# Gathers of the first two sequences moved ahead of the last scan, in a state-space and mixture-of-experts block

### What does this kernel compute?

```python
def attn(x):                       # x: (8, 512, 128)
    xn = layernorm(x) * gamma + beta
    dt = softplus(xn @ W_dt.T + b_dt)
    A_bar = exp(dt[..., None] * A);  B_in = xn @ W_B.T;  C_in = xn @ W_C.T
    Bx = dt[..., None] * B_in[:, :, None, :] * xn[..., None]
    def step(h, a_t, bx_t, c_t):
        h = a_t * h + bx_t
        return h, einsum('bn,bdn->bd', c_t, h)
    return scan(step) + D_param * x

def ffn(x):
    w = softmax(x @ gate_w + gate_b)
    values, experts = top_k(w, 2)
    expert_out = relu(x @ w1[e] + b1[e]) @ w2[e] + b2[e]   # hidden width 512
    return sum over the two chosen experts of value * expert_out

x = x + layernorm(attn(layernorm(x)))
x = x + layernorm(ffn(layernorm(x)))
```

### What does the change do?

The first two sequences get a buffer of their own, `yg_own`, for their gathered rows (NYG was 0, now 2), so those 16 gathers no longer wait for the last `weigh`; the other gathers keep `c_rep`, from its start. The integer count in the routing (`cnt_i`) lies in PSUM instead of SBUF. ALONE goes from 45 to 50. All numbers of URGENCY are replaced by others, so the order of steps differs on every engine.

```diff
-ALONE = 45
+ALONE = 50
...
-NYG = 0
+NYG = 2
...
-URGENCY = {'add': (20.45, 1.2, -89.75, -70.2), ...
+URGENCY = {'add': (-13.7, 1.3, -38.85, -15.45), ...
...
-        cnt_i = sb("cnt_i", [P, E], I32)
...
+        yg_own = sb("yg_own", [P, NYG, TOPK * K, D])
...
+        cnt_i = small_ps[:, 24:24 + E].bitcast(I32)
...
         def yg(b):
 
+            if b < NYG:
+                return yg_own[:, b]
             i = b - NYG
             return c_rep[:].rearrange("p q n t -> p (q n t)")[:, i * TOPK * T:(i + 1) * TOPK * T].rearrange("p (r d) -> p r d", d=D)
...
-                nc.vector.tensor_scalar(cnt_i[:], by_expert(r_pos)[:, :, kk - 1], float(P - 1), None, ALU.add).then_inc(done, 1)
+                nc.vector.tensor_scalar(cnt_i, by_expert(r_pos)[:, :, kk - 1], float(P - 1), None, ALU.add).then_inc(done, 1)
                 dve.wait_ge(done, START_LINKS * g + 2)
-                nc.vector.tensor_scalar(til_i[:], cnt_i[:], 7, None, ALU.logical_shift_right).then_inc(done, 1)
+                nc.vector.tensor_scalar(til_i[:], cnt_i, 7, None, ALU.logical_shift_right).then_inc(done, 1)
```

More of the change, by code:

```diff
@@ L111 @@
 HOP = 0.18
-URGENCY = {'add': (20.45, 1.2, -89.75, -70.2), 'b_spread': (33.75, -92.8, 34.85, -44.65), 'channels': (23.2, 17.4, -37.9, -64.4), 'clear': 14.1, 'count': (-68.05, -79.5, -60.95, -89.45), 'decay': (-17.2, -56.95, 88.7, 444.85), 'delta': (52.2, 48.5, -65.05, 78.2), 'delta_first': 69.45, 'drive': (-6.15, -8.6, 108.8, 66.35), 'dt_add': (24.8, 24.45, -52.15, 49.8), 'dt_first': -47.2, 'gate_bias': (22.15, 44.95, -77.15, -6.5), 'gate_copy': (41.55, 103.5, 7.2, 74.5), 'gate_exp': (-20.65, -1.85, -69.1, 30.0), 'gate_logits': (22.9, -60.05, -41.9, 43.25), 'gate_turn': (-45.5, -24.45, -59.5, -55.75), 'gather': (68.05, 74.3, 6.35, 96.9), 'gx': (7.45, 14.45, 18.4, -43.45), 'id_set': (-48.25, -35.35, -57.9, 57.95), 'id_shift': (-49.15, 74.2, -52.75, -122.55), 'mix': (-76.1, 0.3, -6.0, 56.35), 'mix_scale': (14.55, -49.4, -62.85, 27.7), 'mix_shift': (-37.55, 24.35, -36.45, -98.4), 'norm': (0.15, -12.35, -16.65, 70.65), 'norm_first': -71.8, 'norm_u': (-18.3, -35.35, 15.65, -66.8), 'reduce': (-53.45, -62.65, 35.35, 19.5), 'result': (-30.55, -51.45, -5.7, 27.4), 'rows': (-62.65, -57.9, 31.85, -44.8), 'rows_out': (-64.35, 62.1, 3.7, 67.75), 'scales_all': 64.2, 'scan': (-15.5, 58.3, -7.6, -12.3), 'scatter': (16.45, 30.8, -84.5, -65.65), 'second': (-19.65, -21.85, -41.15, -88.5), 'shift_all': -50.6, 'skip_copy': (62.6, 37.65, 1.8, -63.6), 'slots': (-63.9, -42.95, -43.5, -12.35), 'softmax': (-68.05, 25.6, 46.45, -19.75), 'softplus': (-21.85, 27.05, 31.8, -45.65), 'spread': (24.3, -19.3, 37.1, 66.3), 'starts': (-56.35, -43.9, -98.4, 0.55), 'states': (-66.95, -62.35, 39.2, -74.3), 'stats': (-22.45, -32.65, 7.25, -70.25), 'store': (-45.25, -51.05, 36.45, 54.35), 'tile_copy': (-98.35, 60.5, -87.4, -99.9), 'tile_down': (327.75, 227.2, -63.9, 55.2), 'tile_ids': (13.05, -84.55, -36.6, 91.85), 'tile_keep': (15.55, -71.1, 38.7, 25.65), 'tile_load': (54.4, -35.65, -31.9, -50.3), 'tile_pick': (-32.35, -51.25, 4.45, -3.5), 'tile_relu': (81.75, -42.4, -25.55, -89.05), 'tile_send': (20.15, -8.65, -80.85, -33.8), 'tile_store': (110.5, -12.35, 51.45, -16.4), 'tile_sum': (-89.05, -60.7, -45.75, -77.4), 'tile_turn': (39.35, 13.0, 91.6, -23.25), 'tile_up': (-31.15, -22.45, -6.7, -15.5), 'tile_weights': (21.1, -2.3, -78.05, 2.8), 'turn': (84.75, -76.0, -36.45, -64.7), 'turn_u': (-50.25, 51.35, -80.85, 24.35), 'weigh': (41.15, 11.85, -2.45, 7.85), 'weights_2': 14.1, 'x1': (-26.8, 33.45, -65.2, -49.9), 'x1_scale': (-0.4, -72.25, 41.65, 18.95), 'x2': (-26.45, -86.9, 73.75, -11.9), 'y_scale': (-60.55, -40.35, 3.6, -65.45), 'y_shift': 38.75, 'y_stats': (-71.1, 48.05, 101.0, -87.4), 'yg_load': (39.55, -60.7, 68.85, 12.1)}
@@ new lines @@
+URGENCY = {'add': (-13.7, 1.3, -38.85, -15.45), 'b_spread': (68.25, 65.35, 27.1, 50.6), 'channels': (40.7, -85.05, 33.65, -71.15), 'clear': 60.9, 'count': (53.4, 65.55, -68.05, 7.75), 'decay': (11.6, 52.7, 59.4, 339.5), 'delta': (-24.2, -45.15, 41.35, 3.65), 'delta_first': 22.5, 'drive': (75.55, 49.75, 65.0, 11.05), 'dt_add': (45.85, 76.85, -11.55, -43.9), 'dt_first': 5.5, 'gate_bias': (-35.35, -43.85, -1.9, 72.55), 'gate_copy': (9.15, -4.2, 13.6, 5.65), 'gate_exp': (-38.7, 34.1, 31.45, 70.8), 'gate_logits': (-23.65, -93.15, -22.6, -57.1), 'gate_turn': (72.55, -68.65, -30.1, 21.1), 'gather': (26.75, -68.65, 52.0, 76.2), 'gx': (-52.9, -37.1, -24.2, -7.6), 'id_set': (65.5, 38.4, 55.25, -46.75), 'id_shift': (-1.85, -22.85, 77.3, -47.6), 'mix': (-16.0, 5.25, 14.2, 2.55), 'mix_scale': (61.05, -58.95, 62.05, 6.0), 'mix_shift': (-1.2, 46.15, 39.8, 73.8), 'norm': (49.3, 17.05, -5.75, 51.55), 'norm_first': -37.85, 'norm_u': (-30.85, 42.5, 42.15, -38.85), 'reduce': (7.5, -65.75, 89.75, 70.75), 'result': (6.0, -89.4, -66.05, -39.95), 'rows': (11.8, 52.6, 56.2, 33.25), 'rows_out': (7.05, -52.95, 1.1, 2.4), 'scales_all': -66.9, 'scan': (-33.6, -32.1, 65.25, 75.45), 'scatter': (32.15, 32.15, -26.2, -88.2), 'second': (-53.4, -10.9, 51.25, 38.85), 'shift_all': -88.5, 'skip_copy': (24.35, 54.3, -40.7, -36.25), 'slots': (-54.7, 79.25, -40.2, -67.1), 'softmax': (-52.2, 56.1, 55.35, 31.95), 'softplus': (-46.8, -10.4, 46.9, -52.95), 'spread': (56.1, 21.3, -47.4, -14.0), 'starts': (63.35, -74.45, 46.1, 41.4), 'states': (-21.45, -21.6, -46.15, 29.45), 'stats': (88.85, 21.3, 71.05, 45.45), 'store': (5.0, -52.95, 50.8, 45.85), 'tile_copy': (48.95, -70.45, 42.65, 24.05), 'tile_down': (87.0, 106.85, -7.65, -22.45), 'tile_ids': (45.75, 68.05, -14.15, 26.25), 'tile_keep': (-39.15, -29.15, 58.3, -9.0), 'tile_load': (-47.2, 13.6, -18.35, 13.1), 'tile_pick': (35.8, 259.3, -39.3, -36.85), 'tile_relu': (30.55, 22.5, 87.15, 72.45), 'tile_send': (43.5, -46.0, -14.15, -18.0), 'tile_store': (2.7, 5.5, -38.2, -4.3), 'tile_sum': (56.1, -47.55, 38.05, 44.05), 'tile_turn': (96.4, 47.65, 84.15, -17.2), 'tile_up': (45.35, -24.2, 88.45, 54.65), 'tile_weights': (-44.0, 13.6, -70.45, -72.45), 'turn': (-28.45, 66.8, -4.15, 20.65), 'turn_u': (-10.0, -12.8, 39.5, 74.7), 'weigh': (59.35, -52.2, 40.45, -4.6), 'weights_2': 57.8, 'x1': (23.7, 58.3, -1.45, 69.6), 'x1_scale': (-76.4, -17.4, 68.5, -174.2), 'x2': (39.15, 15.8, -44.65, -52.85), 'y_scale': (0.65, -21.85, 53.95, 40.85), 'y_shift': -70.15, 'y_stats': (-41.3, -14.7, -49.0, 30.75), 'yg_load': (41.5, -0.45, -17.5, 65.0)}
```

### What does the profiler show before the change?

The page is one execution under the profiler, slowest core; times in us unless marked ns, Lnnn a source line. Parts: engine busy times, 40 slices in busy tenths (PEclk is TensorE's granted clock), DMA queues, the critical chain, the costliest instruction groups (busy, mean ns, idle before and its releaser), DMA issues.

```text
span 445.0 us, 10015 instructions
## 1 busy us (share of the span) xinstructions
PE 384.8 (86%) x2787; PEld 308.1 (69%) x2787; DVE 333.6 (75%) x840; ACT 315.8 (71%) x864; POOL 309.2 (69%) x229
## 2 busy tenths in 40 slices
PE   7169999999889998999997999999999885998900
PEld 2036556556446658989987888999998885998800
DVE  5999999999999998989855799995327543342254
ACT  3768486695269578998799799886875773866513
POOL 4779647565689986648983469998777766777720
PEclk9669999999989999999999899999999996999965
DMA  7799999999687869999997599975887687867241
GB/s 196 251 420 323 394 402 363 319 325 337 207 296 269 323 225 321 410 365 320 377 392 227 166 353 392 406 252 161 244 238 203 193 253 207 251 197 212 81 141 48
DMA packets 66724, 123.08 MB, mean 277 GB/s; under 512 B 7808, under 2 KB 38784, under 8 KB 62320
## 3 DMA queue, kind: packets, MB, share of 16 engines
q1 hardware_dynamic: 61632, 113.55, 75.3%
q0 software_dynamic: 4320, 8.89, 6.3%
q10 hardware_dynamic: 720, 0.01, 0.1%
HBM read 106.50 MB, written 15.92 MB: 275 GB/s over the span
## 4 chain that ended last, share of the span: by engine, by line
PE 40%; DVE 15%; DMA 8%; ACT 6%; issue 6%; POOL 4%; SPq 1%; DVEq 0%; POOLq 0%; ACTq 0%
PE out_ps L1458 10%; PE hid_ps L1437 9%; DVE hs L1089 7%; PE y_ps L1367 6%; DMA slots_in<-x,pos 4%; PE u_ps L1437 3%; PE y_ps L1458 3%; ACT hid_t L998 3%; DVE u_ps L1078 3%; PE misc L1407 2%; POOL ch L783 2%; DMA xt<-slots_in 2%; PE gx_ps L1437 2%; POOL slots_in L803 1%; ACT mix L1017 1%
## 5 line engine op out<-in xcount | busy, mean ns | idle before, releaser
L783 POOL TENSOR_TENSOR ch<-hs,c_rep 128x1024 f32<-128x1024 f32 x64 | 151.1, 2363 | 53.2 <-DVE hs L1089 35.8
L1089 DVE TENSOR_TENSOR_SCAN hs<-ab,u_ps 128x512 f32<-128x512 f32 x128 | 149.3, 1200 | 8.1 <-ACT ab L936 8.1
L936 ACT ACTIVATE ab<-dt,decay 128x512 f32<-128x512 f32 x128 | 89.0, 724 | 35.1 <-DVE hs L1089 34.9
L803 POOL DMA_INDIRECT slots_in<-x,pos x64 | 65.2, 1018 | 28.2 <-issue 13.1
L1078 DVE TENSOR_TENSOR u_ps<-b_rep,gx_ps 128x512 f32<-128x512 f32 x128 | 81.8, 677 | 1.7 <-DMA b_rep<-rows_dram 1.5
L1413 PE MATMUL y_ps<-none 128*128 128x512 bf16 x323 | 78.2, 379 | 0.0
L1458 PE MATMUL out_ps<-w_f,hid_t 128*128 x544 | 74.7, 280 | 1.4 <-ACT hid_t L998 1.4
L998 ACT ACTIVATE hid_t<-hid_ps,w_tile 128x128 f32<-128x128 f32 x224 | 64.0, 373 | 14.0 <-PE hid_ps L1437 12.5
L1367 PE MATMUL y_ps<-ident,ch 128*128 128x128 f32 x512 | 67.5, 275 | 3.9 <-POOL ch L783 3.6
L1458 PEld LDWEIGHTS out_ps<-w_f,hid_t 128*128 128x128 f32 x544 | 66.2, 192 | 2.6 <-issue 1.9
L1367 PEld LDWEIGHTS y_ps<-ident,ch 128*128 128x128 f32 x512 | 58.5, 142 | 13.2 <-POOL ch L783 9.6
(11 more groups left out here) (147 smaller groups left out, 488.1 us busy)
## 6 DMA issues: line engine op xcount, KB each, us to landing
b_rep<-rows_dram SPq DMA_DIRECT2D x64, 512.0 KB, 7.0
c_rep<-rows_dram SPq DMA_DIRECT2D x32, 1024.0 KB, 8.5
w_tile<-w_rows SPq DMA_DIRECT2D x92, 258.0 KB, 4.3
xt<-slots_in SPq DMA_DIRECT2D x20, 258.0 KB
slots_out<-ot SPq DMA_DIRECT2D x33, 128.0 KB
slots_in<-w_f SPq DMA_DIRECT2D x2, 1483.5 KB, 14.0
x<-x SPq DMA_DIRECT2D x8, 256.0 KB, 5.8
out<-mix SPq DMA_DIRECT2D x8, 256.0 KB, 3.3
```

The costliest lines, as they stand in the source:

```text
L783: nc.gpsimd.tensor_tensor(ch[:, n % NCH], hs[:, n % NH], c_rep[:, r // 2, 2 * (r % 2):2 * (r % 2) + 2].rearrange("p n t -> p (n t)"), ALU. ...
L803: nc.gpsimd.indirect_dma_start(out=slots_in[g % SETS], out_offset=bass.IndirectOffsetOnAxis(pos[:, r // K, K * b + r % K:K * b + r % K + 1 ...
L936: nc.scalar.activation(ab[:, i % NA], dt[:, b % 2], ACT.Exp, scale=decay[:, 2 * r + h:2 * r + h + 1]).then_inc(s["decayed"], 1)
L1089: nc.vector.tensor_tensor_scan(hs[:, n % NH, h * T:(h + 1) * T], ab[:, i % NA], u_ps[i % NU][:], 0.0, ALU.mult, ALU.add).then_inc(s["scann ...
```

### How long did it take before?

| | before |
|---|---|
| median of 3 runs | 449.09 us (447.09 to 452.59) |
| the profiled execution | 446.81 us, span 445.0 us |
| mean granted TensorE clock | 0.947 of full speed |
| TensorE busy | 384.8 us (86%) |
| VectorE busy | 333.6 us (75%) |
| ScalarE busy | 315.8 us (71%) |
| GpSimd busy | 309.2 us (69%) |

### Faster or slower?

New time over old: 0.9947, so faster.

| | before | after |
|---|---|---|
| median of 20 runs | 447.40 us (445.19 to 453.32) | 445.28 us (442.69 to 449.13) |
| the profiled execution | 446.81 us, span 445.0 us | 445.44 us, span 443.6 us |
| mean granted TensorE clock | 0.947 | 0.951 |

The ratio of the kernel after to the kernel before is 0.9947, with a 95% interval of 0.9923 to 0.9971: about 2.4 us faster, within 2%. The ratios here leave disturbed runs out, so they can differ a little from the ratio of the medians.

What follows compares the result with a forecast made beforehand. It took VectorE to set the time until the last scan (308 us), then nearly gapless TensorE and GpSimd, then a fixed 23 us chain. Sum: 449 - 10 (tiles) + 3 (scan stage) - 1 (shift) = 441 us, range 431 to 450.

Steps and rivals of the forecast that it cites:

- GpSimd loses 21 us in the tail, and that would not shorten it by itself: From 308 to 422 us: 16 of 48 gathers leave, GpSimd loses 21 us; no shortening alone, TensorE idles only 12 us.
- Five more tiles may run before the last scan: Five tiles' matmuls may move from the stage after the last scan to before it, worth about 10 us.
- 10 us of TensorE work are worth 10 us: From 308 to 422 us: about 10 us less TensorE work was counted as 10 us off the kernel's time.
- The scan stage loses 3 us: Before the last scan: gathers in line with weigh steps, and extra tiles loading ScalarE, cost 3 us.
- The shift, 1 us: The shift now reading PSUM, 1.10 us against 0.17 to 0.2: perhaps 0.9 us four times, partly hidden; 1 us counted.

### Why the prediction came out wrong in size

The prediction was 441 us, 8 us faster than the 449 known then (20 runs gave 447.4); the measured change is 2.4 us, in the right direction.

- **GpSimd loses 21 us in the tail, and that would not shorten it by itself: half right.** Only 10 of the 16 gathers started before the last scan's end, and GpSimd's work in the tail fell from 83.5 to 77.0 us. That the gathers don't hold the tail where they stood in the old order is borne out: with all 16 left out there the ratio was 0.9966 (0.9927 to 1.0004), and GpSimd then waited 18.8 us at one place for tiles that TensorE had not finished. But GpSimd was taken for no bound at all, and near the end it is one (third point).
- **"Five more tiles may run before the last scan", worth 10 us: this step failed.** It took the new ALONE, the number of the first tile that must wait for the last scan, for a number of tiles that move. At the last scan's end the kernel before had begun 42 tiles, fewer than its ALONE of 45, and the kernel after 45, in a scan stage 2.6 us longer. TensorE's work behind that point fell from 103.7 to 102.3 us, so 1.4 us and not 10. In the old order TensorE had little room: of the 128 us up to 308 us it was idle for 4.1, and 7.1 went to matmuls without use. In the new order 18.8 us of them were idle or without use, and still no more tiles ran. One hold is in the trace: the rows of the second of the four groups of sequences were in place only at 233.0 us, and no tile began from 227.5 to 241.2 us.
- **10 us of TensorE work are worth 10 us: failed too.** With a quarter of the second layer left out in 46 tiles, 10 us of work by count, the old order gained 2.0 us (ratio 0.9956, 0.9919 to 0.9992) and the new one 1.9. In the old order TensorE's last matmul then came 3.7 us sooner, but GpSimd's last row did not: the 47 gathers and sends that stand in its line behind the last group's scatters (the writes of token rows into the experts' slots) take 61.3 us nearly without a gap, and the span ends 18.7 us after the last of them. So the tail isn't bound by the amount of work of one engine alone. In the kernel before, 16 gathers less brought 1.5 us, 8 scatters of the last group less 2.1, TensorE's 10 us less 2.0, and the last two together 6.2 (ratio 0.9861, 0.9803 to 0.9920). The lines of the engines are fixed in order and meet at the same steps, and most of what is taken from one becomes a wait in it or behind another.
- **The scan stage loses 3 us: the size about right, by luck, for neither of the two reasons given shows.** The last scan ends 3.5 us later on average in four profiles of the new order than in five of the old, 309.0 against 305.5, and the ranges overlap by 1 us. It was to come from weigh steps behind the gathers and from ScalarE under more tiles. A scan does wait 4.1 us for a weigh once, but at 148.0 us, where no gather has started, and just as long with the gathers put back late; and the scans' waits for ScalarE fell from 8.1 to 5.1 us. VectorE's eight products of two inputs in SBUF took 11.1 us instead of 7.3, as five more of them meet a GpSimd multiplication. With the gathers put back late these still take 10.1 us. So both come with the new order and not with the gathers, and the prediction had no term for them.
- **The shift, 1 us: not settled by the times, and smaller in the traces.** Alone it gave 0.9969 (0.9935 to 1.0003), and without it the change kept 0.9969 (0.9942 to 0.9995). The prediction counted 0.9 us four times; of the four shifts in the kernel before two were long (2.08 and 1.10 us), and with the count in PSUM the copy that follows the shift waits instead, so that both together took 0.6 us less.

The main cause of the small gain: the work of TensorE that was to leave the tail did not leave it (103.7 and 102.3 us), and 10 us less of it, tried by leaving work out, brought only 2; in the old order GpSimd's line stands beside TensorE's near the end, and why it was no more in the new one isn't shown. The tail did get 4 us shorter (138.8 to 134.7 us from the last scan's end), not 10, as TensorE's gaps in it fell from 11.8 to 7.7 us; the scan stage took a good part of the 4 back. The early gathers matter for the new order: with them put back behind the last weigh, and nothing else moved, it was 7 us slower than the change whole, since the last group's scatters came 8 us later and VectorE, ScalarE and TensorE each waited 10 us behind them. With 10 gathers ahead of the last scan's end, 20 instead of 24 stand between it and those scatters, and 18 instead of 24 behind them. What stays open is how the 2.4 us divide between the order and the early gathers: a part alone would have needed an order planned for it, and none was tried.

### What carries over to other kernels?

Before you price work that moves into another stage, look whether the engine that must take it has idle time there, and how much of its busy time is filler. Leaving the work out altogether, with the order kept, shows cheaply what it is worth in that order; in another order it can be worth more (here 1.5 us in the old one, while putting it back late cost 7 in the new one). In a program with fixed lines on every engine, look for the step at which several lines meet before you take the busiest engine for the bound. When an operand is moved to free one instruction of a wait, look whether the next one inherits it.

### What did the hardware show?

A shift of 8 int32 values per partition took 0.17 us or up to 2.31 us. With its input in SBUF its end falls together with that of a GpSimd multiplication where one is running. The shifts of the kernel before and the multiplications beside them:

```profile
112.33 2.08 DVE L1184 TENSOR_SCALAR til_i<-cnt_i 128x8 int32<-128x8 int32 x1
...
254.19 1.10 DVE L1184 TENSOR_SCALAR til_i<-cnt_i 128x8 int32<-128x8 int32 x1
```

```profile
112.04 2.35 POOL L783 TENSOR_TENSOR ch<-hs,c_rep 128x1024 f32<-128x1024 f32 x1 [3.45 <-DVE hs L1089]
...
252.89 2.37 POOL L783 TENSOR_TENSOR ch<-hs,c_rep 128x1024 f32<-128x1024 f32 x1 [2.56 <-DVE hs L1089]
```

112.33 + 2.08 = 114.41 beside 112.04 + 2.35 = 114.39, and 255.29 beside 255.26. With the count back in SBUF in the new order, three of the four shifts took 1.64, 2.31 and 1.61 us, each up to the end of such a multiplication; with the count in PSUM all four took 0.17 us in both orders. But the copy two instructions behind the shift still reads and writes SBUF, and it then took the wait over. The kernel after:

```profile
110.49 0.17 DVE L1187 TENSOR_SCALAR til_i<-route_ps 128x8 int32<-128x8 int32 x1
...
110.77 1.36 DVE L1190 CAST til<-til_i 128x8 f32<-128x8 int32 x1
```

```profile
109.76 2.35 POOL L786 TENSOR_TENSOR ch<-hs,c_rep 128x1024 f32<-128x1024 f32 x1 [3.44 <-DVE hs L1092]
```

The copy ends at 112.13 us, the multiplication at 112.11. Three of the four copies took 1.36, 2.04 and 1.36 us; in the kernel before all four took 0.16. Shift and copy together took 4.2 us in the old order with the count in SBUF and 3.6 with it in PSUM, and 6.4 and 5.6 in the new one. The Trainium skill, on the page "SBUF — State Buffer" under "SBUF: two separate sides", calls the port pair that VectorE and GpSimd share an exclusive lock: whichever starts first, a GpSimd instruction or a VectorE one that uses both ports (in a 2-port mode, or with two inputs in SBUF), holds it for its whole instruction. These ends agree with it.
